# Moving the fronts of two tiles behind a normalisation, and two bias additions behind a scale chain

**Trace summary.** The page is one execution under the profiler, slowest core; times in us unless marked ns, Lnnn a source line. Parts: engine busy times, 40 slices in busy tenths (PEclk is TensorE's granted clock), DMA queues, the critical chain, the costliest instruction groups (busy, mean ns, idle before and its releaser), DMA issues.

```text
span 337.0 us, 5982 instructions; the slowest of 8 cores (334.1 to 337.0 us)
## 1 busy us (share of the span) xinstructions
PE 284.5 (84%) x2174; PEld 122.6 (36%) x2182; DVE 263.0 (78%) x404; ACT 247.7 (73%) x453; POOL 84.7 (25%) x140
## 2 busy tenths in 40 slices
PE   4498879999899899999989999997298976854975
PEld 4187536432232232322322333332023532331642
DVE  4662679878879979799798897898518779999951
ACT  3367554889789989799799797676185899996332
POOL 6745200110244000010100010353500065446110
PEclk9879999999999999999999999999589999795999
DMA  4984553452013021225436430000000000000011
GB/s 100 155 202 106 211 145 80 117 142 90 3 46 117 22 79 30 79 61 160 119 108 202 148 97 1 2 4 1 1 2 0 2 1 0 0 0 2 0 63 62
DMA packets 14997, 23.29 MB, mean 69 GB/s; under 512 B 3352, under 2 KB 10360, under 8 KB 14584
## 3 DMA queue, kind: packets, MB, share of 16 engines
q0 software_dynamic: 3728, 14.94, 16.0%
q1 hardware_dynamic: 11240, 7.97, 9.0%
HBM read 19.50 MB, written 3.34 MB: 68 GB/s over the span
## 4 chain that ended last, share of the span: by engine, by line
PE 49%; ACT 17%; DVE 15%; issue 7%; DMA 7%; POOL 3%; SPq 0%; ACTq 0%; DVEq 0%; POOLq 0%
PE banks L1125 14%; PE banks L1093 11%; DVE unit_max L712 8%; PE banks L1604 4%; PE banks L965 4%; PE banks L1109 4%; ACT probs L871 3%; DMA h<-in_W,idx 3%; PE banks L1008 2%; ACT work L1552 2%; PE banks L1363 2%; ACT k L1575 2%; DMA q<-q_dram 2%; DMA max_dram<-max_turned 1%; PE banks L981 1%
## 5 line engine op out<-in xcount | busy, mean ns | idle before, releaser
L871 ACT ACTIVATE probs<-banks 128x512 f32<-128x512 f32 x256 | 137.0, 606 | 28.3 <-PE banks L1109 26.6
L712 DVE TENSOR_REDUCE unit_max<-banks 128x1 f32<-128x1024 f32 x128 | 149.5, 1214 | 6.6 <-PE banks L1093 5.7
L1109 PE MATMUL banks<-q,k 50*128 50x512 f16 x256 | 81.3, 389 | 13.5 <-DVE attn L735 9.0
L1125 PE MATMUL banks<-probs,v 128*32 128x256 f32 x1024 | 82.9, 397 | 1.2 <-ACT o L877 1.1
L1093 PE MATMUL banks<-k,q 48*128 48x512 f16 x256 | 78.5, 382 | 4.6 <-DVE unit_max L712 4.1
L1125 PEld LDWEIGHTS banks<-probs,v 128*32 128x32 f32 x1024 | 20.6, 109 | 44.3 <-ACT probs L871 24.2
L1093 PEld LDWEIGHTS banks<-k,q 48*128 48x128 f16 x256 | 16.0, 94 | 54.4 <-DVE unit_max L712 28.1
L1109 PEld LDWEIGHTS banks<-q,k 50*128 50x128 f16 x256 | 18.1, 93 | 29.6 <-ACT probs L871 15.6
L599 POOL TENSOR_SCALAR work<-work,w_scale 128x1024 f32<-128x1024 f32 x16 | 17.9, 1118 | 38.5 <-DVE w_scale L779 28.2
L560 POOL DMA_DIRECT2D work<-in_w2t x8 | 5.9, 735 | 64.2 <-ACT w1q L903 61.2
L1363 PE MATMUL banks<-w1q,xq_t 128*128 128x512 bf16 x62 | 16.1, 409 | 5.6 <-ACT xq_t L1377 4.6
(11 more groups left out here) (181 smaller groups left out, 401.6 us busy)
## 6 DMA issues: line engine op xcount, KB each, us to landing
work<-in_w1t POOLq DMA_DIRECT2D x8, 512.0 KB, 5.7
work<-in_w2t POOLq DMA_DIRECT2D x8, 512.0 KB, 4.2
q_dram<-w2q SPq DMA_DIRECT2D x24, 64.0 KB
q<-q_dram SPq DMA_DIRECT2D x14, 96.0 KB
k<-k_dram SPq DMA_DIRECT2D x4, 288.0 KB, 6.3
wo_sb<-in_wo POOLq DMA_DIRECT2D x1, 1024.0 KB, 7.8
b_sb<-in_b POOLq DMA_DIRECT2D x1, 1024.0 KB, 9.8
ln_g_sb<-in_ln_g POOLq DMA_DIRECT2D x1, 1024.0 KB, 7.1
```

The lines of the kernel that those rows point to most:

```text
L712: dve.tensor_reduce(unit_max[:, s % 2, c:c + 1], banks[:, bank:bank + 2, :], AXY, ALU.max).then_inc(S.s1_read, 1)
L871: act.activation(probs[:, k % SLOTS, x], score_bank(use_at["item", k, x]), ACT.Exp).then_inc(S.exp, 1)
L1109: pe.matmul(score_bank(use), k6[rows, g, kt * P:(kt + 1) * P], q6[rows, half, g * TILE_HEADS:(g + 1) * TILE_HEADS, :], start=True, stop=Tr ...
L1125: last = pe.matmul(banks[j * VW:(j + 1) * VW, PV_BANK, 0:HQ], v[:, kt, g, :], probs[:, k % SLOTS, x, jt, :], start=(kt == 0), stop=(kt == ...
```

**Old kernel.**

| what | value |
|---|---|
| median of 3 runs | 340.83 us (339.47 to 342.62) |
| the profiled execution's own time | 338.8 us |
| its span, slowest core (core 2) | 337.0 us |
| spans of the eight cores | 334.1 to 337.0 us |
| busy: TensorE, VectorE, ScalarE, GpSimd | 284.5, 263.0, 247.7, 84.7 us |
| chain that ended last: PE, ACT, DVE | 49%, 17%, 15% of the span |
| granted TensorE clock, 221.8 to 233.7 us | 1.00 |
| granted TensorE clock, 233.7 to 241.9 us | 0.67 |
| granted TensorE clock, 241.9 to 246.5 us | 0.50 |
| granted TensorE clock, 246.5 to 251.7 us | 0.97 |

**Task.**

```python
h = W_eff[x]                                        # 4 x 1024 tokens, 512 wide
h = h + attn(layernorm(h), Wq, Wk, Wv, Wo)          # 32 heads of 16, 8 key heads, softmax
h = h + ffn(layernorm(h), w1, b1, ln_g, ln_b, w2, b2)

def bitlinear158(x, w, b):
    xq = act_quant(rms_norm(x))                     # scale 127 / max|x|, rounded
    wq = weight_quant(w)                            # -1, 0, 1 times a scale
    return einsum('bsd,od->bso', xq, wq) + b
# ffn: bitlinear158 (512 -> 2048), silu, gelu, layer_norm, bitlinear158 (2048 -> 512)
```

**Modification.** On VectorE the statistics of tiles 0 and 1 stay at step STEPS - 13; the other eight stages of the fronts go from there to step STEPS - 12, so behind `normalise(13)`. TensorE's transposes of the rounded tiles go one step later. On GpSimd `rms_x2 1` goes in front of `add_b2 0`, the addition of the second bias to tile 0.

```diff
-EARLY_TENSOR = {STEPS - 7: "xt 0",
-                STEPS - 3: "xt 1",
+EARLY_TENSOR = {STEPS - 6: "xt 0",
+                STEPS - 2: "xt 1",
                 STEPS + 1: "u 0"}
 EARLY_SCALAR = {STEPS - 1: "copy_xq_t 0, copy_xq_t 1"}
-EARLY_VECTOR = {STEPS - 13: "stats_h1 0, stats_h1 1, norm_x2 0, max_x2 0, scale_x2 0, quantise_x2 0, norm_x2 1, max_x2 1, scale_x2 1, quantise_x2 1",
+EARLY_VECTOR = {STEPS - 13: "stats_h1 0, stats_h1 1",
+                STEPS - 12: "norm_x2 0, max_x2 0, scale_x2 0, quantise_x2 0, norm_x2 1, max_x2 1, scale_x2 1, quantise_x2 1",
                 STEPS - 4: "clip 0, clip 1, clip 2, clip 3, clip 4, clip 5"}
...
-FFN_POOL = ("rstd_h1 0, rms_x2 0, rstd_h1 1, add_b2 0, rms_x2 1, add_b2 1, rstd_h1 2, rms_x2 2, add_b2 2, "
+FFN_POOL = ("rstd_h1 0, rms_x2 0, rstd_h1 1, rms_x2 1, add_b2 0, add_b2 1, rstd_h1 2, rms_x2 2, add_b2 2, "
             "rstd_h1 3, rms_x2 3, add_b2 3, rstd_g 0, rstd_g 1, rms_y 0, rstd_g 2, rms_y 1, rstd_g 3, "
             "rms_y 2, rms_y 3")
```

**Outcome.** New time over old: 0.9732, so faster.

The kernel after takes 331.93 us (median of 4 runs, 331.44 to 332.89), the kernel before, run beside it, 341.35 us (339.47 to 342.62): a ratio of 0.9732, with a 95% interval of 0.9678 to 0.9785. It is faster by 2.7%.

The account below looks back on a forecast made before the run. The prediction took TensorE to be held by one PSUM bank until VectorE's late normalisation of segment 13. Pause 7.2 plus clock 1.3 gave 8.5 us, so 340.8 - 8.5 = 332.3 us, range 330.3 to 335.0 us.

Parts of the forecast that it names:

- The pause: TensorE's 8.24 us wait for VectorE's normalisation of segment 13: 7.2 us leave the path, about 1 us of idle time remains.
- The clock: Behind the pause, granted clock 0.50: three steps come 1.13 us apart, not 1.55 us, saving 1.3 us.
- The transposes one step later and the bias additions: On TensorE and GpSimd: both move within slack, so they change the time by 0.
- The fronts themselves: On VectorE behind the normalisation: they stay hidden, as it has nothing to do for over 9 us before the next.
- The rival: Fronts' chain exposed before TensorE's later transposes; the 7.2 us pause moves there with its slow clock: about 342 us, held unlikely.
- Everything behind: The rest of the kernel after the changed place: a chain within each core, so it moves up as a whole.

**Why the prediction was right.**

The main cause of the gain: VectorE's normalisation of a finished segment came 7.65 us behind the statistics of the fronts, and so the segment's outputs held one of the three PSUM banks that the scores take in turn; TensorE stood still for 8.24 us, and ScalarE with it (8.37 us). With the normalisation 0.31 us behind the statistics TensorE waits 0.90 us. That it is the bank, and not VectorE's order of work as such, is shown by a kernel that kept every order, normalised just as late (7.68 us), but had a bank of its own for these outputs: 332.88 us, a ratio of 0.9722, as good as the change itself (0.9732). "Perfetto Trace Analysis" of the Trainium skill, section "Optimizing Tensor Performance", advises to rotate products through PSUM banks so that the reading of one overlaps the next products; this trace agrees, and adds a limit: with three banks in rotation, one late reader stopped all products for 8.24 us.

Point by point:

- The pause was forecast to shrink by 7.2 us, and to leave about 1 us. It shrank by 7.34 us (8.24 to 0.90 us).
- The clock was forecast to give 1.3 us, as three steps of 1.55 us would come 1.13 us apart. The granted clock, 0.50 (1.2 GHz) behind the long pause, was 1.00 (2.4 GHz) behind the short one, and 1.31 us went between the two normalisations. The Trainium skill, page "TensorE: Matmul & The Clock Gate", section "Part 1: The HAM clock gate", has TensorE at 1.2 GHz when idle and at 2.4 GHz when busy; the trace agrees, with 0.50 behind the pause of 8.24 us. The term by itself was sized too small: with the pause only filled with products, the clock stayed at 1.00 and this stretch lost 1.62 us. The 1.13 us had been read where TensorE also computes products for the row maxima between two steps. In the changed place it has none, and the steps at full clock come 0.90 to 1.13 us apart, 1.03 us in the mean of four; three times 1.55 - 1.03 us is 1.56 us.
- The transposes one step later and the bias additions were forecast at 0. They are not quite: with the fronts moved alone that stretch took 8.70 us, with all three parts 9.01 us, so the other parts cost 0.3 us there. The traces place it around the transposes: from the last weighing in front of them to the turning of the next segment's outputs it is 3.49 us with all three parts (243.00 to 246.49 us) and 3.18 us with the fronts alone (236.45 to 239.63 us), while the four steps ahead take 4.13 and 4.14 us. So it is the transposes' later place, as far as traces tell; the two parts were not run apart. In the kernel's time this does not show: the fronts alone took 333.61 us, the whole change 331.93 us, and the intervals of their ratios overlap. That the two normalisations came 1.31 us closer, as good as the forecast 1.3 us, is thus in part luck: 1.62 us from the clock, less 0.3 us that had been put at nothing.
- The fronts themselves stayed hidden, as forecast: VectorE ended them at 244.1 us on core 1 and then sat idle for 2.83 us before the next normalisation, and the transposes of the first rounded tile began at 244.13 us, 2.7 us after its rounding had ended. Before the change VectorE had sat idle for 9.91 us between the two normalisations (core 2), and the fronts went into that gap. The rival, a pause that only moves in front of them, did not happen.
- Everything behind was forecast to move up as a whole. In the median it did (77.0 us from the last normalisation to the end, in both kernels), but the single cores spread from 75.3 to 78.2 us, where they lay within 76.7 and 77.3 us before.

The sum was 8.5 us; the cores' median span fell by 8.45 us. The forecast of 332.3 us stands beside 331.93 us. That nearness owes something to chance: the medians of the slowest cores lie 9.4 us apart, not 8.5 us, and the forecast started from 340.8 us where the kernel before took 341.35 us beside the result. The interval of the ratio allows a gain of 7.3 to 11.0 us.

Of the two smaller parts, the scale chain ahead of the bias addition is worth something only while the fronts stand in front of the normalisation: alone, it shortened the pause to 7.03 us, and the kernel by a ratio of 0.9955 (0.9922 to 0.9988). In the whole change that gain is contained in the larger one, and does not add to it.

**What to carry to other kernels.**

Where several users take PSUM banks in turn, look at the slowest reader of any of them: a small operation (0.5 us here) that an engine does in order behind a long chain can stop the products for the whole length of that chain. Either put the reader first, or give the result a bank outside the rotation; here they gave 2.7% and 2.8%, the same within the noise. A pause is worth more than its length if TensorE's clock falls in it, but a part of this size (1.6 us in each core) can be too small for the time of the slowest core: with the clock alone mended that time fell by 0.3 us, with an interval from 1.5 us less to 0.9 us more. Read it from the same stretch in all cores. And read the price of a step at full clock in the place that changes, not in a stretch where the engine has other work between the steps.

**What the runs showed of the hardware.**

The rounding of a tile on VectorE (a TENSOR_SCALAR, 128x512 f32) takes 0.49 us, but 1.42 us where GpSimd adds the bias at the same time. Timeline of the kernel before, core 2:

```profile
236.86 1.26 POOL L1480 TENSOR_TENSOR h<-h,b_sb 128x512 f32<-128x512 f32 x1
236.99 1.42 DVE L1439 TENSOR_SCALAR wq_sb<-wq_sb,c_qs 128x512 f32<-128x512 f32 x1
...
240.93 0.49 DVE L1439 TENSOR_SCALAR wq_sb<-wq_sb,c_qs 128x512 f32<-128x512 f32 x1
```

The rounding ends 0.29 us behind GpSimd's addition, as if it had mostly waited for it. A second case bears this out. In the kernel with the fronts moved alone (core 2) the rounding of the second tile began 0.32 us before an addition ended, took 0.60 us, and ended 0.28 us behind it:

```profile
237.24 1.27 POOL L1481 TENSOR_TENSOR h<-h,b_sb 128x512 f32<-128x512 f32 x1
...
238.19 0.60 DVE L1440 TENSOR_SCALAR wq_sb<-wq_sb,c_qs 128x512 f32<-128x512 f32 x1
```

The small instructions of the scale chain (128x1) took the same 0.16 to 0.21 us beside an addition as without one; only the reciprocal started 0.15 us later. "GPSIMD Engine Reference" of the Trainium skill, section "Specifications", says that GpSimd shares its SBUF interfaces with VectorE, and that it contends with VectorE instructions in a 2-port mode or with two SBUF inputs. The 0.93 us between the two durations agree with a contention; whether this rounding runs in such a mode is not shown by any run. With the bias addition moved behind the scale chain the first rounding took 0.49 us on the same core, and with the fronts moved alone 1.43 us.

What follows the last normalisation is one program in all kernels, but its length differs from core to core. The stretch to the end in cores 3 and 6 of the kernel after:

```profile
249.60:327.80 78.20, 59.59 (x264) 29.33 (x264) 60.22 (x97) 54.79 (x76) 24.87 (x44) 0.91 0.04 14
```
```profile
250.80:326.20 75.40, 54.77 (x259) 28.90 (x264) 60.23 (x97) 54.81 (x76) 24.90 (x44) 0.98 0.04 15
```

The busy times of VectorE and ScalarE are equal; TensorE's are 59.59 and 54.77 us (with five products missing from the second record), at a granted clock of 0.91 and 0.98, and the stretch differs by 2.8 us: the longer one had the lower clock. What decides on the clock of a core there was not tried.
